# Expert weights split into f16 pairs during the edge gathers, kept in a DRAM scratch, and loaded as pairs

## The edit

The gather-stage buffers now start at column 0 of `wall`, with two raw and two cut buffers of 1024 columns in front. Weights are handled in 32 blocks of 128 x 1024 (16 of W1, 16 of W2). SyncE loads a raw block, ScalarE writes the high half and VectorE the low half into a cut buffer (high and low in separate halves), and SyncE stores it to a scratch in DRAM. This goes on inside the loop over the 25 query tiles: two blocks a tile in the first 8, one a tile in the next 16. When the gather stage ends, 16 DMAs of 1 MB load all pairs; there is no split after that and none before the gather loop. The expert matmuls read the halves contiguously. The buffers of the split at the end (`split_hi`) are gone.

```diff
-    EARLY = 1
+    BLK = 1024
+    NB = E * K * H // BLK
...
+    w1pair = nc.dram_tensor("w1_pair", (E * K * P, 2 * BLK), F16).ap()
+    w2pair = nc.dram_tensor("w2_pair", (E * K * P, 2 * BLK), F16).ap()
...
+        wraw = [room(BLK) for _ in range(2)]
+        wcut = [room(BLK).bitcast(F16).rearrange("p (h n) -> p h n", h=2) for _ in range(2)]
...
-        wpair = wall[:, :].bitcast(F16).rearrange("p (n h) -> p n h", h=2)
+        wpair = wall[:, :].bitcast(F16).rearrange("p (e b h n) -> p e b h n", e=E, h=2, n=BLK)
...
SyncE:
-            for e in range(EARLY):
-                load_expert(e, early_in)
+            def store_cut(rows, c, b, n):
+                held(sp, passed, split_low, n + 1)
+                sp.dma_start(rows[bass.ds(c * P, P), :], wcut[b].rearrange("p h n -> p (h n)")).then_inc(cut_stored[b], 16)
+            for c in range(2):
+                load_w1(c, c)
...
+            with sp.Fori(0, NB // 2 - 1) as i:
+                for b in range(2):
+                    store_cut(w1pair, 2 * i + b, b, 2 * i + b)
+                    load_w1(2 * i + (2 + b), b)
...
-            for e in range(EARLY, E):
-                load_expert(e, late_in)
+            for b in range(2):
+                sp.wait_ge(cut_stored[b], 16 * (NB + 1))
+            for e in range(E):
+                for half, rows in enumerate((w1pair, w2pair)):
+                    sp.dma_start(wpair[:, e, K * half:K * half + K, :, :].rearrange("p b h n -> p b (h n)"),
+                                 rows[e * K * P:(e + 1) * K * P, :].rearrange("(b p) n -> p b n", p=P)).then_inc(late_in, 16)
...
ScalarE:
+            def cut_high(n, turn, b):
+                held(act, passed, raw_in[b], 16 * turn + 16)
+                held(act, passed, cut_stored[b], 16 * turn + 16)
+                s.activation(wcut[b][:, 0, :], wraw[b], ACT.Copy, scale=UP).then_inc(split_cast, 1)
...
-            for i in range(EARLY_PAIRS):
-                split_pair(i)
...
+            with act.Fori(0, NB // 2) as i:
+                query_tile(i)
+                for b in range(2):
+                    cut_high(2 * i + b, i, b)
+            with act.Fori(0, NB // 2) as i:
+                for b in range(2):
+                    query_tile(2 * i + (NB // 2 + b))
+                    cut_high(2 * i + (NB + b), i + NB // 2, b)
+            query_tile(T - 1)
...
-            act.wait_ge(late_in, 32 * (E - EARLY))
-            with act.Fori(0, PAIRS - EARLY_PAIRS) as i:
-                split_pair(i + EARLY_PAIRS)
...
TensorE:
-            pe.wait_ge(split_even, PAIRS)
-            pe.wait_ge(split_odd, PAIRS)
+            pe.wait_ge(late_in, 32 * E)
+            pe.wait_ge(pos_ready, 1)
...
VectorE (its loops over query tiles are cut as ScalarE's):
+            def cut_low(n, b):
+                held(dve, passed, split_cast, n + 1)
+                v.scalar_tensor_tensor(wcut[b][:, 1, :], wraw[b], UP, wcut[b][:, 0, :], ALU.mult, ALU.subtract).then_inc(split_low, 1)
...
-            with dve.Fori(0, PAIRS - EARLY_PAIRS) as i:
-                split_pair(i + EARLY_PAIRS)
```

More of the change, by code:

```diff
@@ L104, in gps_layer @@
         xn = sb("xn", [P, T, D])
-        cursor = [EARLY * WC]
+        cursor = [0]
         def room(cols):
@@ L285, in gps_layer @@
         bank = [ctx.enter_context(nc.psum_tensor(f"bank{i}", [P, 512], F32)) for i in range(8)]
-        w1e = wall[:, :].rearrange("p (e c) -> p e c", e=E)
-        wpair = wall[:, :].bitcast(F16).rearrange("p (n h) -> p n h", h=2)
+        wpair = wall[:, :].bitcast(F16).rearrange("p (e b h n) -> p e b h n", e=E, h=2, n=BLK)
         ROUTER_BANKS = tuple(zip(range(0, CHUNK * K, 4), (2, 3, 5)))
@@ L292, in gps_layer @@
         CC = 1024
[L293 to L297, removed]
         passed = sem("passed")
@@ L308, in gps_layer @@
         bcast_in = sem("bcast_in")
-        early_in = sem("early_in")
+        raw_in = [sem(f"raw_in{k}") for k in range(2)]
+        cut_stored = [sem(f"cut_stored{k}") for k in range(2)]
         late_in = sem("late_in")
@@ L395, in gps_layer @@
         split_low = sem("split_low")
-        split_even = sem("split_even")
-        split_odd = sem("split_odd")
         xe_transposed = sem("xe_transposed")
@@ L430, in _, with load_w1, load_w2 @@
             sp.dma_start(wr_s[:, :, :], Wr.rearrange("(k p) n -> p k n", p=P)).then_inc(weights_in, 16)
[L432 to L436, removed]
-            for e in range(EARLY):
-                load_expert(e, early_in)
+            w1rows = W1.rearrange("e (k p) n -> (e k p) n", p=P)
+            w2rows = W2.rearrange("e h d -> (e h) d")
+            def load_w1(c, b):
+                sp.dma_start(wraw[b], w1rows[bass.ds(c * P, P), :]).then_inc(raw_in[b], 16)
+            def load_w2(c, b):
+                sp.dma_start(wraw[b].rearrange("p (m d) -> p m d", d=D),
+                             w2rows[bass.ds(c * (BLK // D * P), BLK // D * P), :].rearrange("(m p) d -> p m d", p=P)).then_inc(raw_in[b], 16)
+            def store_cut(rows, c, b, n):
[3 more added lines that the diff above has]
+                load_w1(c, c)
             for c in range(NC):
@@ L446, in _ @@
             sp.dma_start(xtile[:, 0, :], x[0:P, :]).then_inc(xtile_in, 16)
+            with sp.Fori(0, NB // 2 - 1) as i:
[3 more added lines that the diff above has]
+            for b in range(2):
+                store_cut(w1pair, NB - 2 + b, b, NB - 2 + b)
+                load_w2(b, b)
+            with sp.Fori(0, NB // 2 - 1) as i:
+                for b in range(2):
+                    store_cut(w2pair, 2 * i + b, b, 2 * i + (NB + b))
+                    load_w2(2 * i + (2 + b), b)
+            for b in range(2):
+                store_cut(w2pair, NB - 2 + b, b, 2 * NB - 2 + b)
             with sp.Fori(0, T - 2) as t:
@@ L662, in _, with query_tile @@
                 s.activation(wfc_pair[:, a, 0], wfc_hi[0], ACT.Copy).then_inc(fc_split, 1)
-            act.wait_ge(early_in, 32 * EARLY)
-            for i in range(EARLY_PAIRS):
-                split_pair(i)
+            for b in range(2):
+                act.sem_inc(cut_stored[b], 16)
             act.wait_ge(xs_used, T + 1)
-            with act.Fori(0, T) as t:
+            def query_tile(t):
                 s.activation(xs[0], xn[:, t, :], ACT.Copy).then_inc(xs_ready, 1)
@@ L726, in _ @@
             s.activation(pr[:, :, :], lg[:, :, :], ACT.Exp).then_inc(rt_act, 1)
-            act.wait_ge(late_in, 32 * (E - EARLY))
-            with act.Fori(0, PAIRS - EARLY_PAIRS) as i:
-                split_pair(i + EARLY_PAIRS)
             b1_cols = vcol[:, VB1:VB1 + E * KH].rearrange("p (e k) -> p e k", k=KH)
             act.wait_ge(rows_stored, 16 * NC)
+            act.wait_ge(pos_ready, 1)
             def activate(w, a):
@@ L993, in _ @@
                 ins.then_inc(marks_used, 1)
-            pairs = wpair.rearrange("p (e n) h -> p e n h", e=E)
+            pairs = wpair
             def up_steps(w, a, e):
@@ L1003, in up_steps @@
                             n += 1
-                            c = k * H + m * P
-                            ins = mm(bank[2 * a + m // 4][:, m % 4 * P:(m % 4 + 1) * P], pairs[:, e, c:c + P, wh],
+                            ins = mm(bank[2 * a + m // 4][:, m % 4 * P:(m % 4 + 1) * P], pairs[:, e, k, wh, m * P:(m + 1) * P],
                                      xeT[a][xh][:, k * P:(k + 1) * P], start=(n == 1), stop=(n == K * len(PARTS)))
@@ L1016, in down_steps @@
                         n += 1
-                        c = K * H + m * D
-                        ins = mm(bank[4 + a][:, 0:D], h_pair[a][xh][:, m * P:(m + 1) * P], pairs[:, e, c:c + D, wh],
+                        ins = mm(bank[4 + a][:, 0:D], h_pair[a][xh][:, m * P:(m + 1) * P], pairs[:, e, K + m * D // BLK, wh, m * D % BLK:m * D % BLK + D],
                                  start=(n == 1), stop=(n == KH * len(PARTS)))
@@ L1270, in _, with query_tile @@
             dve.wait_ge(bcast_in, 48)
-            with step.loop(T, 2) as t:
+            def query_tile(t):
                 held(dve, passed, groups_added, t + 1)
@@ L1278, in _ @@
                 v.bn_stats(st[:, t, :], xn[:, t, :]).then_inc(m1_added, 1)
+            with step.loop(NB // 2, 2) as i:
+                query_tile(i)
+                for b in range(2):
+                    cut_low(2 * i + b, b)
+            with step.loop(NB // 2, 4) as i:
+                for b in range(2):
+                    query_tile(2 * i + (NB // 2 + b))
+                    cut_low(2 * i + (NB + b), b)
+            query_tile(T - 1)
             dve.wait_ge(m1_added, T + 1)
```

## What the kernel has to compute

```python
edge_index = jnp.stack([src, dst])
xn = _layernorm(x, axis=-1)
x = x + _L0_gnn_ref(xn, edge_index, ...) + _L0_mix_ref(xn[None], ...)[0]
x = x + _L0_ffn_ref(_layernorm(x, axis=-1)[None], Wr, br, ln_g, ln_b, W1, b1, W2, b2)[0]
# in _L0_ffn_ref, for all experts e; the two with the largest router probability are kept:
xe = xn[None, :, :] * ln_g[:, None, :] + ln_b[:, None, :]
h = jax.nn.gelu(jnp.einsum('end,edh->enh', xe, W1) + b1[:, None, :], approximate=False)   # W1 (8, 256, 1024)
y = jnp.einsum('enh,ehd->end', h, W2) + b2[:, None, :]                                    # W2 (8, 1024, 256)
```

## Baseline

| | |
|---|---|
| time, median of 3 (lowest, highest) | 1291.9 us (1290.45, 1292.71) |
| profiled execution: its time, its span | 1293.47 us, 1291.6 us |
| busy share of the span: PE, DVE, ACT, POOL | 73%, 54%, 31%, 45% |
| largest entry of the chain that ended last | POOL wall L511 (edge gathers) 27% |
| DVE and ACT on the split in that chain | L1248 1%, L653 1%, L651 1% |
| POOL at L511 from 230 to 430 us: idle for issue alone | 47.5 us in 156 pieces, longest 0.3 us |
| gather loop; expert tiles | 144.54 to about 690 us; from 874.63 us |

### Its profile

The page is one execution under the profiler, slowest core; times in us unless marked ns, Lnnn a source line. Parts: engine busy times, 40 slices in busy tenths (PEclk is TensorE's granted clock), DMA queues, the critical chain, the costliest instruction groups (busy, mean ns, idle before and its releaser), DMA issues.

```text
span 1291.6 us, 29242 instructions
## 1 busy us (share of the span) xinstructions
PE 937.3 (73%) x7711; PEld 761.1 (59%) x7712; DVE 701.2 (54%) x1714; ACT 404.0 (31%) x1010; POOL 577.9 (45%) x539
## 2 busy tenths in 40 slices
PE   0799347776666988988873591107999999999993
PEld 0588235555444877777762481106777777777782
DVE  5776444333333655555544948885555555555551
ACT  1232330000000322222220360384444444544541
POOL 0000477777777777777772000402333434334321
PEclk9999669888888999989996555557999999999997
DMA  9100523333333333333334940001233323233224
GB/s 233 41 0 0 159 87 104 102 106 102 106 102 102 109 110 114 110 113 111 117 104 155 377 168 0 16 0 39 54 57 61 56 54 57 56 58 61 53 42 124
DMA packets 81912, 116.75 MB, mean 90 GB/s; under 512 B 24134, under 2 KB 64157, under 8 KB 81822
## 3 DMA queue, kind: packets, MB, share of 16 engines
q0 software_dynamic: 30720, 69.24, 21.2%
q1 hardware_dynamic: 50560, 46.74, 11.8%
q10 hardware_dynamic: 606, 0.45, 0.2%
HBM read 99.09 MB, written 20.50 MB: 93 GB/s over the span
## 4 chain that ended last, share of the span: by engine, by line
PE 39%; POOL 27%; issue 16%; DVE 9%; ACT 3%; DMA 2%; SPq 1%; POOLq 1%; DVEq 0%; ACTq 0%
POOL wall L511 27%; PE bank L1005 14%; PE bank L1018 12%; PE bank L803 2%; PE bank L810 2%; PE bank L985 2%; PE bank L972 2%; DVE wall L1248 1%; PE bank L790 1%; ACT wall L653 1%; DMA wall<-h_table,idx_s 1%; PE bank L973 1%; DVE xn L1522 1%; PE bank L964 1%; ACT x2T L651 1%
## 5 line engine op out<-in xcount | busy, mean ns | idle before, releaser
L511 POOL DMA_INDIRECT wall<-h_table,idx_s x416 | 416.7, 1002 | 250.4 <-issue 124.3
L1005 PE MATMUL bank<-acc,wall 128*128 128x128 f16 x2688 | 340.5, 223 | 0.2
L1018 PE MATMUL bank<-wall,acc 128*128 x1344 | 325.6, 278 | 2.7 <-DVE acc L1572 2.1
L877 PE MATMUL bank<-wall 128*128 (+1 forms) x832 | 238.2, 450 | 105.4 <-POOLq L515 85.9
L877 PEld LDWEIGHTS bank<-wall 128*128 128x128 f32 x832 | 185.4, 228 | 153.6 <-issue 109.9
L1005 PEld LDWEIGHTS bank<-acc,wall 128*128 x2688 | 226.4, 98 | 49.6 <-issue 1.3
L555 POOL DMA_INDIRECT y_sum<-acc,dest_i x56 | 89.5, 1598 | 229.0 <-DVE acc L1581 192.3
L743 ACT ACTIVATE acc<-bank,acc 128x128 f32<-128x128 f32 x448 | 121.6, 383 | 184.9 <-PE bank L1005 184.9
L548 POOL DMA_INDIRECT xn<-x_rows,take_i x56 | 69.8, 1247 | 200.7 <-DVE take_i L1541 185.2
L1018 PEld LDWEIGHTS bank<-wall,acc 128*128 128x128 f16 x1344 | 130.5, 97 | 5.8 <-issue 3.2
L1237 DVE COPY idx_s<-wall (+1 forms) x48 | 8.8, 184 | 185.8 <-PE bank L877 185.8
(11 more groups left out here) (310 smaller groups left out, 1278.3 us busy)
## 6 DMA issues: line engine op xcount, KB each, us to landing
wall<-in_L_ffn_W SPq DMA_DIRECT2D x16, 1024.0 KB, 12.8
acc<-in_L_ffn_b SPq DMA_DIRECT2D x56, 128.0 KB, 3.1
wall<-h_table,idx_s POOLq DMA_INDIRECT x416
h_table<-acc SPq DMA_DIRECT2D x5, 640.0 KB, 6.0
y_sum<-xn SPq DMA_DIRECT2D x5, 640.0 KB, 8.5
x_rows<-acc SPq DMA_DIRECT2D x5, 640.0 KB, 4.0
out_x<-y_sum SPq DMA_DIRECT2D x1, 3125.0 KB, 12.4
xtile<-in_x SPq DMA_DIRECT2D x24, 128.0 KB
```

What stands on the lines that cost most here:

```text
L511: g.indirect_dma_start(ring[:, slot * GT + j, :], None, table, bass.IndirectOffsetOnAxis(ap=idx_s[:, slot, j:j + 1].bitcast(U32), axis=0)) ...
L877: ins = mm(bank[0][:, 0:D], hot[h][:, j, :], ring[:, g % SLOTS * GT + (h * half + j), :], start=(h == 0 and j == 0), stop=(h == 1 and j == ...
L1005: ins = mm(bank[2 * a + m // 4][:, m % 4 * P:(m % 4 + 1) * P], pairs[:, e, c:c + P, wh], xeT[a][xh][:, k * P:(k + 1) * P], start=(n == 1), ...
L1018: ins = mm(bank[4 + a][:, 0:D], h_pair[a][xh][:, m * P:(m + 1) * P], pairs[:, e, c:c + D, wh], start=(n == 1), stop=(n == KH * len(PARTS)))
```

## Expected

The prediction took the late split alone to hold TensorE after the expert lists, and GpSimd to set the gather stage. It summed 1291.9 - 48 + 8 to about 1252 us, range 1236 to 1272.

## On the chip

The edit saved 3.1% of the run time.

The changed kernel took 1254.03 us (median of 4 runs, 1245.30 to 1257.16) against 1292.31 us of the kernel before (median of 4): ratio 0.9689, 95% interval 0.9633 to 0.9744. The traced execution was the fastest of the four (1245.30 us, span 1243.3 us). A second series, beside its own runs of the kernel before, gave 1258.94 us against 1292.9 (ratio 0.9726, interval 0.9703 to 0.9750) and a second trace of 1255.8 us.

A forecast was written before the change was run, and what follows sets the result against it.

The forecast's parts named there:

- The late split is worth 48 us: After the expert lists: without the split holding TensorE, the first row transpose starts near 826 us, not 874.63; about 48 us saved.
- The larger load at the gather end is free: Gather end: the load grows from 14.7 to 16.8 MB, some 6 us, but ends long before 820 us and costs nothing.
- GpSimd sets the pace and loses 11 to 17 us to VectorE's cuts: Gather stage: GpSimd gathers every 1.25 us; stretched gathers lose 0.2 to 1.3 us per single or double block, 11 to 17 in all.
- The early split's 5 us: Gather stage: 5 us saved because the early split of expert 0, beside which a gather took 6.02 us, goes.
- GpSimd waits for nobody, and the ring of four groups absorbs the transfers: Query loop: GpSimd never waits; 32 MB of transfers, 200 GB/s beside 103 in the first eight tiles, are absorbed by the ring.
- the forecast's way to a slower kernel: Query loop: DMA saturates, ScalarE waits, the ring empties; 14 us a tile instead of 10, about 1344 us; slower given 0.07.
- The contiguous halves change nothing in the expert tiles: Expert tiles: reading contiguous halves should not change them.
- The forecast's 8 us net for the gather stage: Gather stage: 11 to 17 us lost to stretched gathers, less 5 us for the early split, about 8 us net.

## Afterwards

### Why the prediction was right

The main cause of the measured outcome is that the split of experts 1 to 7, which alone held TensorE after the expert lists, left that place: from the lists to the first transpose it took 53.96 us before and 4.30 and 4.18 us in two traces of the changed kernel. Taking out that split alone, in the kernel before, gave 1243.34 us against 1294.16, a gain of 50.8. The changed kernel gained 38.3 and 34.0 us in two series (1254.03 and 1258.94 us), so 12 to 17 us were paid back, in the gather stage. The forecast was 1252 us, in a range from 1236 to 1272.

- *The late split is worth 48 us.* Right: 49.7 and 49.8 us in the two traces, 50.8 when it alone was left out. The forecast's path (one row gather, its landing, the transpose) is what the trace shows, and that gather took 0.94 us instead of 6.23 as well.
- *The larger load at the gather end is free.* Right: from the lists to the transpose nothing waits for it, and the last wait is the row gather's landing; from the last gather to the lists the first trace lost nothing either.
- *GpSimd sets the pace and loses 11 to 17 us to VectorE's cuts (its instructions for the low halves), less 5 for the early split.* The mechanism is right, and the size lies within what the runs spread over. The forecast's 0.2 to 1.3 us for each of the 24 tiles with blocks would be 5 to 31 us; it gives no reason for the 11 to 17 that it takes. Beside the blocks the durations of 192 gathers grew by 7.6 us in one trace of the changed kernel and by 14.4 in the other. With the cuts but no transfers in the loop they grew by 18.8, and with the transfers but without VectorE's cuts by 1.5. The early split's 5 us came as forecast: gather 32 of 416 starts 4.6 us earlier. What the size hangs on is where a gather begins: one that begins inside a cut ends 0.82 us after it, so it takes up to 1.96 us instead of 0.95, while one that runs already when a cut begins is not stretched.
- *GpSimd waits for nobody, and the ring of four groups absorbs the transfers.* Wrong, by some 5 to 7 us. With the transfers but no VectorE cuts, GpSimd idled 5.0 us more over those 192 gathers, and in the changed kernel 6.7 and 5.4 us more. What the step overlooked stands in the kernel's own code: in the middle of each group GpSimd waits for the whole group before it to have landed, to signal TensorE. So the room for a late landing is half a group, four gathers of 1.25 us, and not four groups. With the share of the transfer engines at 0.76 instead of 0.35 some landings came too late for that: those waits came to 8.0 us in the second trace, 0.6 before. In the first trace another wait was larger, 5.8 us for indices. Beside it ScalarE waited 82.3 us for raw blocks and TensorE 48.0 us for ScalarE, which is the forecast's way to a slower kernel, begun but far from its 100 us.
- *The contiguous halves change nothing in the expert tiles.* Right: 415.8 and 415.0 us to the end with them, 414.8 with the interleaved pairs and no late split.

The forecast's 8 us net for the gather stage was 2.6 us in the first trace, of the fastest run, and 15.9 in the second (the start of the expert lists against the kernel before). So it was partly luck that the sum came out within 2 us of the first median: a term that the forecast put at nothing cost 5 to 7 us, and in the first trace the cuts cost less than forecast and the gathers beside the MLP ran 6 us faster.

The two traces of one program differ by 12 us almost wholly in the durations of gathers: 193.2 against 200.0 us busy beside the blocks, and 246.0 against 252.3 us for those behind them. The traces show why. In the first, 4 gathers began in the first 0.35 us of a cut, in the second 11, and without the transfers 19; the gathers that began inside cuts lost 8.0, 13.6 and 17.8 us together. That is most of why the losses without the transfers and without the cuts, 18.8 and 6.5 us, add to more than the 14.3 and 19.8 us that the changed kernel lost. Beside the MLP it is the same with other instructions of VectorE: there each of the 37 and 40 gathers of over 1.00 us began while one ran and ended 0.81 to 0.83 us after it, and the second trace has more of them in the longer ones. What sets how the gathers fall, from run to run and when the transfers are there, was not tested.

The Trainium skill, "SBUF — State Buffer", section "SBUF: two separate sides", says that VectorE and GpSimd share a port pair, and that whichever starts first locks it for a whole instruction. By the same section of the Trainium skill VectorE takes it in a two-port mode, or with two inputs in SBUF against a GpSimd operation that reads SBUF, and while VectorE runs in a two-port mode GpSimd cannot write the descriptors of its transfers. The trace agrees on the order for the gathers: those that began inside a cut were held up, to as much as 1.96 us, and those that had begun before it were not. The cuts took 1.21 to 1.23 us either way, and no run here shows that the port is the cause.

The same page of the Trainium skill, in "A bandwidth-pool intuition that's wrong (but worth ruling out)", has a transfer beside a VectorE `tensor_copy` blocked until about 115 ns after the end of that operation. The trace of the kernel before agrees for the copy that ends a round of the late split:

```profile
826.40 1.32 DVE L1251 COPY wall<-x2s 128x2048 f16 x1 [0.23 <-DVE wall L1248]
```

The first row gather, 6.23 us long from 821.62, ended at 827.85 us, 0.13 us after this copy (826.40 + 1.32 = 827.72). Behind the cuts, which are not copies, the traces show 0.82 us instead; there the measurement decides, and the cost of a hold-up is read from the gather's own duration.

### What to carry to other kernels

Work moved off a stage that it alone holds up is worth what it held up, here 49.7 of the 54.0 us between the lists and the first transpose; what it costs where it goes was set here by the engine that paces that place, GpSimd, not by the engines that do the work. Beside indirect gathers that GpSimd issues back to back, look at how long single gathers take that begin while VectorE runs an instruction of the kind to be added: 32 of them cost 8 to 19 us although VectorE was idle half the time. And the slack of a ring is not its depth but the shortest distance between a transfer and the first wait for its landing, here four gathers.

### What the runs showed of the hardware that was not expected

In the gather loop a gather was held up by the VectorE instruction during which it began, and not by one that began later (the three gathers of 6.0 to 6.3 us in the kernel before, held through two splits and a copy back to back, are an exception that stays open). From gather 22 on, 504 gathers in the seven traces took more than 1.00 us; every one of them began while a VectorE instruction ran, and ended 0.81 to 0.83 us after it. Not every instruction does it. Of the gathers that began at least 0.2 us before the end of the only one running, the cuts held up 73 of 73 and the comparisons of 128x512 f32 (both inputs in SBUF) 200 of 200, but the additions to `acc` that take an input from a PSUM bank held up none of 154.

Leaving out 32 MB of transfers did not make the kernel faster: 1253.59 us without them, 1254.03 and 1258.94 with them. The gathers' idle time fell back to 58.5 us, and their busy time rose to 204.4, because more of them began early in a cut (19, against 4 and 11).

The same program on the same inputs spread over 1245.30 to 1260.30 us in eight runs; the two that were traced differ by how many gathers began early in a cut, and beside the MLP in other VectorE instructions. The kernel without the blocks spread over 1235.98 to 1239.40 in four.
